# End of a step in a convolution and Fourier phase: next pair's transposes, statistics and copies ahead of the outer layer, two kernel mixtures later

**Profiler page.** How to read it: one execution, slowest core, us unless ns; L and a number is a source line. 1 busy time by engine, 2 the same in 40 slices (tenths; PEclk the granted TensorE clock), 3 DMA queues, 4 the chain that set the end, 5 groups by cost and what they waited for, 6 DMA issues and landing times. The chain is left out here.

```text
span 1805.4 us, 43952 instructions; the slowest of 8 cores (1783.4 to 1805.4 us)
## 1 busy us (share of the span) xinstructions
PE 1669.9 (92%) x19058; PEld 963.2 (53%) x19058; DVE 1084.7 (60%) x2370; ACT 1058.0 (59%) x1469; POOL 486.7 (27%) x392
## 2 busy tenths in 40 slices
PE   4999999999999849999999999999977788997998
PEld 2666666666666623443343333333357334546996
DVE  4666767777777544666666666665443676723332
ACT  2444555555555419778888888888823245572332
POOL 0033344334433532333323333333240000010000
PEclk8788999999999969999999999999975678996999
DMA  7322333433340010110111110000010622100001
GB/s 197 85 63 63 83 69 71 105 69 69 66 104 25 19 29 20 44 42 24 42 36 36 53 36 24 19 13 12 1 31 4 110 50 46 22 2 2 4 4 30
DMA packets 76973, 82.31 MB, mean 46 GB/s; under 512 B 54748, under 2 KB 57436, under 8 KB 75740
## 3 DMA queue, kind: packets, MB, share of 16 engines
q1 hardware_dynamic: 76776, 79.44, 18.8%
HBM read 65.69 MB, written 13.73 MB: 44 GB/s over the span
## 5 line engine op out<-in xcount | busy, mean ns | idle before, releaser
L1294 ACT ACTIVATE b_e<-b_scores,b_k 128x1024 f32<-128x1024 f32 x256 | 270.8, 1108 | 91.6 <-PE b_scores L1218 90.4
L1218 PE MATMUL b_scores<-b_qa,b_ka 64*128 64x512 f32 x1024 | 255.9, 618 | 2.3 <-DVE b_k L1375 2.3
L1303 ACT ACTIVATE b_e<-b_e 128x2048 f32<-128x2048 f32 x128 | 244.9, 1913 | 8.7 <-issue 1.1
L1225 PE MATMUL b_attn<-b_e,b_xn 128*64 128x512 f32 x1024 | 247.9, 605 | 1.5 <-ACT b_e L1303 1.5
L1225 PEld LDWEIGHTS b_attn<-b_e,b_xn 128*64 128x64 f32 x1024 | 62.1, 136 | 172.0 <-issue 127.1
L1218 PEld LDWEIGHTS b_scores<-b_qa,b_ka 64*128 64x128 f32 x1024 | 88.6, 187 | 110.1 <-issue 100.9
L1094 POOL TENSOR_TENSOR b_st<-b_st,b_minus_half 128x8 f32<-128x8 f32 x64 | 105.0, 1641 | 154.4 <-DVE b_st L1344 154.4
L1089 POOL TENSOR_TENSOR b_sqr<-b_cen 128x512 f32<-128x512 f32 x64 | 66.5, 1039 | 275.2 <-DVE b_cen L1338 275.2
L2454 DVE TENSOR_REDUCE c_top<-c_rows 128x1 f32<-128x512 f32 (+3 forms) x192 | 102.1, 555 | 50.7 <-PE c_rows L2117 31.9
L2352 ACT ACTIVATE shared<-c_keys 128x512 f32<-128x512 f32 (+3 forms) x192 | 89.7, 491 | 68.6 <-PE c_keys L2136 43.2
L263 POOL TENSOR_TENSOR a_st<-a_st,a_minus_half 128x2 f32<-128x2 f32 x32 | 22.5, 703 | 330.4 <-DVE a_st L777 249.2
(11 more groups left out here) (384 smaller groups left out, 3550.3 us busy)
## 6 DMA issues: line engine op xcount, KB each, us to landing
a_image<-xp_dram SPq DMA_DIRECT2D x64, 289.0 KB, 8.1
a_xs<-xc_dram SPq DMA_DIRECT2D x16, 512.0 KB, 6.4
a_xr<-x_dram SPq DMA_DIRECT2D x32, 256.0 KB, 9.3
x_scratch<-a_x SPq DMA_DIRECT2D x32, 256.0 KB, 2.7
n_x2in<-x_scratch SPq DMA_DIRECT2D x32, 256.0 KB, 2.7
b_m_in<-stu_m_dram SPq DMA_DIRECT2D x16, 512.0 KB, 4.5
bounce_scratch<-c_parts SPq DMA_DIRECT2D x8, 384.0 KB, 4.2
c_qs<-bounce_scratch SPq DMA_DIRECT2D x24, 128.0 KB, 5.0
```

The costliest lines, as they stand in the source:

```text
L1218: t = pe.matmul(scores[:, kb % 2, h * HT:(h + 1) * HT], ka[rows, m % 2, kb * P:(kb + 1) * P], qa[rows, m % 2, :], start=True, stop=True)
L1225: t = pe.matmul(attn[h * C:(h + 1) * C, m % 2, :], xn[:, m % 3, token_block(kb), :], e2[:, kb % 4, h * HT:(h + 1) * HT], start=(kb == 0), ...
L1294: act.activation(e1[:, kb % 4], scores[:, kb % 2], ACT.Exp, bias=k2[:, m % 2, kb * 32:kb * 32 + 1]).then_inc(S["e1"], 1)
L1303: act.activation(e2[:, pair], e1[:, pair], ACT.Exp).then_inc(S["e2"], 2)
```

**Old kernel.**

| what | value |
|---|---|
| time, median of 3 runs | 1789.06 us (1788.41 to 1792.53) |
| the profiled execution: its time / span of its slowest core | 1807.24 us / 1805.4 us |
| PE busy | 1669.9 us, 92% |
| DVE busy | 1084.7 us, 60% |
| ACT busy | 1058.0 us, 59% |
| POOL busy | 486.7 us, 27% |

**Task.**

```python
x = x + _L0_conv_ref(_gn(x), ...)   # 3x3 convolution, kernel mixed per sample
x = x + _L1_conv_ref(_gn(x), ...)   # Fourier layer and two-layer network

# L0: per sample
attention = softmax(relu(mean(x) @ reduction_kernel) @ attention_kernel / 30.0)
w_mixed = einsum("bk,khwio->bhwio", attention, conv_kernels)     # 4 kernels
y = relu(batchnorm(conv3x3(x, w_mixed) + attention @ bias))

# L1
fty = rfft(xt, axis=-1); f1 = einsum("bixy,ioy->boxy", fty[..., :16], cw1)
ftx = rfft(xt, axis=-2); f2 = einsum("bixy,iox->boxy", ftx[:, :, :16, :], cw2)
h = irfft(f1) + irfft(f2)
h2 = relu(h @ ff_w0 + ff_b0) @ ff_w1 + ff_b1                     # 64 -> 256 -> 64
return layer_norm(h2) * ln_g + ln_b
```

**Change tried.** TensorE transposes `x1` of the next pair ahead of `outer` in place of behind it. ScalarE takes the copies `channels_first` of the next pair ahead of its `outer`, at the end of a step in place of at the start of the next. VectorE's statistics are cut from `height_first` and `moments`, and are taken for the next pair right behind `mixture`. Of the three weight blocks one is mixed at the end of the step as before (now behind the statistics), the second in the next step between `moments` and `shift2`, the third there between `variance` and `mixed`. No operation is added or dropped.

```diff
 # TensorE, step
                 hidden(q, e, 1)
-                outer(q, e)
                 if more:
                     if start:
                         pe.wait_ge(S["sm_in"], q + 3)
                     x1_transposes(q + 1, 1 - e)
+                outer(q, e)
 # ScalarE, step
-                channels_first(q, e)
                 if q:
                     centre(q - 1, 1 - e)
...
                     weights(q + 2, e)
+                if more:
+                    channels_first(q + 1, 1 - e)
                 outer(q, e)
 # VectorE
-                height_first(q, e)
+            def moments(q, e):
+
+                a = st[:, 2 * e:2 * e + 2, 1, :]
                 dve.wait_ge(S["x1_stats"], q * 4 + 4)
...
             def step(q, e):
-                statistics(q, e)
+                height_first(q, e)
+                moments(q, e)
+                if q and more:
+                    kernel(q + 1, 1 - e, 1)
                 shift2(q, e)
...
                 if q:
                     variance(q - 1, 1 - e)
+                    if more:
+                        kernel(q + 1, 1 - e, 2)
                 mixed(q, e)
...
                 if start:
                     mixture(q + 2, e)
-                    for j in range(3):
-                        kernel(q + 2, e, j)
+                if more:
+                    statistics(q + 1, 1 - e)
+                if start:
+                    kernel(q + 2, e, 0)
```

More of the change, by code:

```diff
@@ L660, in _ @@
             act.wait_ge(S["set_up"], SET_UP + 4)
+            channels_first(0, 0)
             for q in range(PAIRS):
@@ L899, in _ @@
                 kernel(1, 1, j)
+            statistics(0, 0)
             for q in range(PAIRS):
```

**After the run.** Faster: a run takes 0.5% less time than it did.

The changed kernel takes 1781.54 us (median of 5 runs, 1778.69 to 1781.83), against 1789.06 us before: 7.5 us less by the medians. The ratio is 0.995 with a 95% interval of 0.9938 to 0.9962, so the change is faster by about 0.5%. The time lies inside the forecast range (1778 to 1794 us), but the win is about two and a half times the 3 us forecast, and it is past the bound of 0.3% inside which I had put the likeliest case. Some executions of every kernel here run some per cent longer with a lower granted clock on one die or both; the times and ratios in the text leave them out.

A forecast was written before the change was run, and what follows sets the result against it. The prediction took TensorE as the bound in a steady step, with only a few waits left to win. 9.5 us won minus 6.2 us lost at the mode mixing left some 3 us, giving 1786 us, range 1778 to 1794 us.

The forecast's parts named there:

- the likeliest case: Whole kernel: time within 0.3% of before, chance 0.49; faster by over 0.3% had 0.33, slower by over 0.3% had 0.18.
- Both waits go: TensorE: the outer layer's 0.33 us wait for ReLU and the second height-transpose group's 0.30 us wait for a copy disappear.
- 0.63 us a step, 9.5 us in 15 steps: TensorE, outer layer and height transposes: gain from removing the idle times of 0.33 and 0.30 us.
- The waits stand in 15 steps: TensorE, steady steps: the 0.63 us of waits was counted in each of 15 steps.
- A weight block ahead of the shift moves it back by 0.44 us: VectorE, ahead of the shift: a 1.26 us block in 0.82 us of idle time delays the shift by 0.44 us.
- the mixing has no slack: Mode mixing: its weight load already started as ScalarE's scaled spectra landed, so TensorE waits the full 0.44 us more.
- 14 steps lose 6.2 us: Mode mixing: TensorE waits 0.44 us more in each of 14 steps, 6.2 us lost.
- The third block just fits: VectorE, ahead of the mixed modes' copies: 1.26 us of work in 1.46 us of slack costs nothing.
- The feared loss of 0.6 us a step: Mixed modes' transposes: block stretched beside GpSimd's normalisation past 0.2 us spare, copies late, 14 steps lose, near 1795 us.
- The sum: Whole kernel: 9.5 us won minus 6.2 us lost, some 3 us won, giving 1786 us.
- its low end: Whole kernel: 1778 us, if the mixing had slack after all and nearly all of the 9.5 us stays.

**Why the direction was right and the win larger than forecast.**

The kernel became about 0.5% faster because TensorE, which was busy 440.5 of 450 us in the middle of this phase before, lost two of its stops in each of 14 steps. The outer layer no longer waits for the second hidden layer's ReLU, since 1.9 us of transposes stand between them, and the height transposes no longer wait for copies that alternated with statistics taken behind three weight blocks. From start to start this is worth 1.05 us a step; the mode mixing, which now waits for a shift held up by a weight block, gives 0.43 us back. The 0.62 us that remain are 8.7 us in 14 steps, and on core 0 the steps together are shorter by just that, 546.6 to 537.9 us.

- *Both waits go, the outer layer's and the one among the height transposes.* Right, and shown: no idle time is left at either place.
- *They are worth 0.63 us a step, 9.5 us in 15 steps.* This is the step that failed. I added up the idle times of the rows, 0.33 us ahead of the outer layer and 0.30 us among the height transposes. From start to start the hidden layer's stretch shrank by 0.39 us and the height transposes' by 0.50 us, and the new order saved 0.16 us more in two changeovers, from one operation to the next. Each height transpose lasts 0.22 us by its record, while in an unbroken run of sixteen one starts every 0.07 us; so the row counts the stop as idle only from the end of the last record on. By an estimate from these numbers the stop is worth 0.30 + 0.22 - 0.07 = 0.45 us, most of the 0.50 us measured. The Trainium skill, on the page "TensorE: Matmul & The Clock Gate", section "Step-by-step: what each phase is for", says that the draining of one matmul overlaps the filling of the next in a stream, and that an isolated one can't hide its drain. This case agrees in kind: sixteen height transposes take 1.14 us in one go and 1.64 us with a stop of 0.30 us in the middle. The page "Perfetto Trace Analysis" of the Trainium skill, section "Tensor Engine Instruction (MATMUL, LD_WEIGHTS)", says that the end of a matmul is an estimate while its start is reported; here too the distances between starts account for the whole win, and the idle times for too little of it.
- *The waits stand in 15 steps.* One too many. In the last of them the pair after next is missing, VectorE has no blocks to mix, and the trace of before shows neither idle time there (the height transposes take 1.14 us). 14 x 1.05 is 14.7 us, where I had 9.5 us.
- *A weight block ahead of the shift moves it back by 0.44 us, the mixing has no slack, and 14 steps lose 6.2 us.* Right that it costs, and that the mixing had no slack (before and after it starts 0.05 to 0.06 us behind the end of ScalarE's scaled spectra); the size fits partly by luck. From the start of the convolution to that of the mixing it is 3.11 us in place of 2.68 us, 0.43 us more, 6.0 us in 14 steps. With the second block put back to the end of the step the kernel took 1775.32 us, 0.992 of before, and its step was 35.40 to 35.43 us in place of 35.75 us. So only 0.32 to 0.35 us of it is the block's; the rest, some 0.1 us, stays without it, because TensorE comes to the mixing sooner than the second normalisation can follow, which I had not counted.
- *The third block just fits ahead of VectorE's copies of the mixed modes.* Right: the copies behind it ended 0.37 us ahead of their readers, and it took 1.32 us, no longer than the second. GpSimd's power of the normalisation runs beside it; its wider operations start only 1.1 us after the block does, so whether those would stretch it stays open. The feared loss of 0.6 us a step there, the way to 1795 us, didn't come.
- *The sum.* 9.5 - 6.2 should have been 14.7 - 6.0. The direction held, but "within 0.3%" had the largest chance, and the win was past that bound. That the time lies in the range owes something to luck: its low end stood for a mixing with slack, which this one had not; the time came there because the two stops were worth more.

The parts of the change don't add up, which I had not said in advance. With TensorE's order alone changed the kernel took 0.9994 of the time before, and with VectorE's order alone 0.9997. In the first case the height transposes waited for what the outer layer had saved; in the second the outer layer still waited, and what the mixing lost (3.25 us from the convolution's start to its own in most steps, 0.57 us more than before) ate the 0.50 us gained at the height transposes. And with the whole change but all three blocks mixed at the end of the step, behind the statistics, the time was 1.0006 of before: the copies of the height transposes then came 1.1 us later than in the changed kernel. The pieces are one move along one chain, from the hidden layer's ReLU through the transposes, statistics and copies to the height spectra.

**What to carry to other kernels.**

On a nearly saturated TensorE, price a stop by the distance between starts with and without it, and not by the idle time in the row. A step of the same trace in which the stop doesn't occur can give it: in the last of the 15 steps before the change the height transposes took 1.14 us in place of 1.64 us, which prices their stop at 0.50 us. The hidden layer's stretch was still 2.06 us there, against 1.92 us after the change, so that step gives only part of the other. Here 0.63 us of idle time, together with the order that went with it, was worth 1.05 us. When work is moved out of one wait, look for the next wait on the same chain, since moving only half of the chain won nothing twice. And idle time ahead of an instruction on the chain (0.82 us here) takes only work that is shorter than it; a 1.26 us block there cost 0.32 to 0.35 us of each step, while the place with 1.28 us to spare, ahead of the copies of the height transposes, took the same block without moving them.

**What the runs showed of the hardware.**

A short stop in a stream of small matmuls cost more than the gap that the profile shows: 0.50 us for a gap of 0.30 us among the height transposes (64x64), and 0.39 us for 0.33 us between two runs of 512-column matmuls. That the order of operations alone is worth 0.16 us a step in changeovers was not expected either: the 128x512 matmuls of the outer layer took 3.49 us to the next start with the width spectra behind it, and 3.59 us with the transposes of x1 behind it.
